# Probability-value products in halves of 256 queries, spread over the groups of scores

### What is the reference?

```python
q = _rope(split_heads(x @ Wq + bq))
k = _rope(split_heads(x @ Wk + bk))
v = split_heads(x @ Wv + bv)
scores = jnp.einsum('bhqd,bhkd->bhqk', q, k) / np.sqrt(D_K)
probs = jax.nn.softmax(scores, axis=-1)
attn = jnp.einsum('bhqk,bhkd->bhqd', probs, v)
```

### What was edited?

Each tile's products are cut into two halves, of query columns 0 to 255 and 256 to 511. A table (`HALVES_BY`) says how many of a block's 64 halves have been issued behind each group: where the kernel before issued a whole tile (4 products) or none, there are now one or two halves (4 or 8 products of half the columns). A block's first halves stand behind group 3's scores and not behind group 2's. The semaphore that counts multiplied tiles (`pv_s`) is raised by a tile's second half. `room_free`, the ring and the exponentials stay as they are.

```diff
--- before.py
+++ after.py
@@ -56,6 +56,8 @@
 SIZES = (4, 3, 3, 3, 4, 3, 3, 3, 3, 3) * 4
 NGRP = len(SIZES)
 FIRST = tuple(sum(SIZES[:n]) for n in range(NGRP))
+SPREAD = (1, 2, 4, 6, 7, 9, 10, 12, 14, 15)
+HALVES_BY = (0,) + tuple(16 * (n // 10) + SPREAD[n % 10] for n in range(1, NGRP - 1)) + (2 * KT,)
 RINGS = (0, 4, 7, 11)
 RING = 14
 ACC = 7
@@ -763,12 +765,14 @@
                                        q_sb[j][0:QKROWS, h, :], start=True, stop=True)
                 mm.then_inc(sc_s, 1)
 
-            def products(par, t):
-
+            def half_products(par, t, half):
+
+                cols = slice(half * (CH // 2), (half + 1) * (CH // 2))
                 for h in range(GH):
-                    mm = pe.matmul(ps[VW * h:VW * (h + 1), ACC, :], v_sb[par][:, t, h * VW:(h + 1) * VW], prob[:, place(t * GH + h), :],
-                                   start=(t == 0), stop=(t == KT - 1))
-                mm.then_inc(pv_s, 1)
+                    mm = pe.matmul(ps[VW * h:VW * (h + 1), ACC, cols], v_sb[par][:, t, h * VW:(h + 1) * VW], prob[:, place(t * GH + h), cols],
+                                   start=(t == 0 and half == 0), stop=(t == KT - 1), skip_group_check=True)
+                if half == 1:
+                    mm.then_inc(pv_s, 1)
 
             def block_of_queries(u, loaded, gg, par, j, after):
 
@@ -779,17 +783,17 @@
                     pe.wait_ge(exp_s, u * NGRP + (n - 1 + AHEAD))
                     scores(n, par, j)
                     if n >= 2 or after:
-                        for t in tiles_done(n - 2):
-                            if t == 0:
+                        for i in halves_after(n - 2):
+                            if i == 0:
                                 pe.wait_ge(v_in[par], (gg // 2 + 1) * 16)
                                 pe.wait_ge(o_s, u + 1)
-                            products(par, t % KT)
+                            half_products(par, i // 2, i % 2)
 
             def last_products(gg, par):
                 pe.wait_ge(exp_s, (gg + 1) * NC * NGRP + AHEAD)
                 for n in (NGRP - 2, NGRP - 1):
-                    for t in tiles_done(n):
-                        products(par, t)
+                    for i in halves_after(n):
+                        half_products(par, i // 2, i % 2)
 
             def attention(run):
                 for g in range(NG):
@@ -1421,6 +1425,13 @@
     return range(before // GH, now // GH)
 
 
+def halves_after(n):
+
+    n %= NGRP
+    before = HALVES_BY[n - 1] if n else 0
+    return range(before, HALVES_BY[n])
+
+
 def room_free(n):
 
     return tile_of(n - 4) if n >= 4 else tile_of(n - 4 + NGRP) - KT
```

### What does the profiler show before the change?

One profiled execution on the slowest core, in us unless ns is written; L12 is line 12 of the kernel. 1 busy time (PEld: TensorE's weight loads), 2 busy tenths in 40 slices (PEclk: granted clock), 3 DMA queues, 4 the chain that ended last, 5 costly groups with the idle time before them and its releaser, 6 DMA issues.

```text
span 2992.6 us, 64901 instructions
## 1 busy us (share of the span) xinstructions
PE 2686.0 (90%) x27180; PEld 1110.9 (37%) x27180; DVE 811.4 (27%) x1721; ACT 2069.8 (69%) x1553; POOL 176.9 (6%) x86
## 2 busy tenths in 40 slices
PE   6999796969696999999899999899999999989977
PEld 3555443434342333333333333333333333333336
DVE  4555657575663001000010001000100010000137
ACT  2233102020305999989899999899999999989951
POOL 2111003030303000000000000000000000000011
PEclk9999897979798999999999999999999999999999
DMA  3000103030316500000500000320000000000222
GB/s 115 28 28 28 42 8 120 14 113 14 98 28 141 82 11 17 14 11 11 82 19 10 11 15 16 44 48 11 17 14 11 11 18 12 11 11 17 93 75 71
DMA packets 101095, 115.22 MB, mean 39 GB/s; under 512 B 12427, under 2 KB 79257, under 8 KB 100761
## 3 DMA queue, kind: packets, MB, share of 16 engines
q1 hardware_dynamic: 99530, 110.21, 15.0%
q10 hardware_dynamic: 1302, 1.05, 0.1%
HBM read 68.78 MB, written 42.43 MB: 37 GB/s over the span
## 4 chain that ended last, share of the span: by engine, by line
PE 51%; ACT 27%; DVE 10%; issue 9%; ACTq 1%; DMA 1%; SPq 0%; DVEq 0%; POOL 0%; POOLq 0%
ACT room L978 26%; PE ps L762 19%; PE ps L769 13%; PE ps L548 7%; PE ps L693 6%; PE ps L622 2%; PE ps L529 2%; DVE room L1280 1%; PE ps L662 1%; ACT room L852 1%; DVE room L1079 1%; PE ps L831 1%; DVE room L1123 1%; DVE ln_stats L1058 1%; DVE room L1332 1%
## 5 line engine op out<-in xcount | busy, mean ns | idle before, releaser
L978 ACT ACTIVATE room<-ps 128x1536 f32<-128x1536 f32 (+1 forms) x1280 | 1857.7, 1539 | 102.1 <-PE ps L762 95.8
L762 PE MATMUL ps<-room 99*32 99x512 bf16 x16384 | 1127.1, 383 | 106.3 <-issue 37.1
L769 PE MATMUL ps<-room 128*32 128x512 f32 x8192 | 1076.3, 598 | 15.2 <-DVE room L1332 7.3
L762 PEld LDWEIGHTS ps<-room 99*32 99x32 bf16 x16384 | 406.2, 96 | 1075.0 <-ACT room L978 635.5
L1332 DVE COPY room<-ps 128x512 f32<-128x512 f32 x32 | 22.1, 692 | 1797.0 <-PE ps L769 1797.0
L852 ACT ACTIVATE room<-ps 128x1024 f32<-128x1024 f32 (+2 forms) x81 | 74.4, 933 | 562.3 <-PE ps L529 534.4
L548 PE MATMUL ps<-room 128*128 128x512 f32 x640 | 305.9, 635 | 49.5 <-DVE room L1216 27.8
L769 PEld LDWEIGHTS ps<-room 128*32 128x32 f32 x8192 | 250.4, 111 | 242.5 <-DVE room L1332 17.7
L693 PE MATMUL ps<-room 128*128 128x512 f32 x512 | 227.3, 601 | 8.4 <-DVE room L1265 8.4
L548 PEld LDWEIGHTS ps<-room 128*128 128x128 f32 x640 | 128.2, 205 | 211.6 <-issue 178.5
L529 PE MATMUL ps<-ident,room 128*128 128x128 f32 (+2 forms) x650 | 102.3, 311 | 91.2 <-DVE room L1079 49.7
(11 more groups left out here) (125 smaller groups left out, 1031.3 us busy)
## 6 DMA issues: line engine op xcount, KB each, us to landing
room<-q_parts SPq DMA_DIRECT2D x192, 64.0 KB
room<-k_parts SPq DMA_DIRECT2D x24, 384.0 KB
room<-in_L_attn_x SPq DMA_DIRECT2D x16, 512.0 KB, 3.9
v_scratch<-room SPq DMA_DIRECT2D x8, 1024.0 KB, 4.6
room<-v_scratch SPq DMA_DIRECT2D x8, 1024.0 KB, 12.3
attn_scratch<-room SPq DMA_DIRECT2D x256, 32.0 KB, 1.6
room<-attn_scratch SPq DMA_DIRECT2D x16, 512.0 KB, 6.9
k_parts<-room SPq DMA_DIRECT2D x48, 128.0 KB, 3.4
```

Source lines behind the costliest of these rows:

```text
L762: mm = pe.matmul(ps[VW * c:VW * (c + 1), bank_of(n) + i, :], k_sb[par][0:QKROWS, h, keys], q_sb[j][0:QKROWS, h, :], start=True, stop=True)
L769: mm = pe.matmul(ps[VW * h:VW * (h + 1), ACC, :], v_sb[par][:, t, h * VW:(h + 1) * VW], prob[:, place(t * GH + h), :], start=(t == 0), sto ...
L978: act.activation(prob[:, ring:ring + SIZES[n], :], ps[:, bank:bank + SIZES[n], :], ACT.Exp, scale=DK ** -0.5).then_inc(exp_s, 1)
```

### How fast was the old version?

| what | value |
|---|---|
| median of 3 executions | 2992.1 us (2991.11 to 2994.87) |
| the profiled execution: its time, its span | 2994.45 us, 2992.6 us |
| PE busy over the span | 2686.0 us (90%) |
| ACT busy | 2069.8 us (69%) |
| DVE busy | 811.4 us (27%) |
| mean granted TensorE clock | 0.955 |
| exponentials, line 978, all 1280 | 1857.7 us busy, 102.1 us idle before them |
| scores, line 762, 16384 matmuls | 1127.1 us busy |
| products, line 769, 8192 matmul instructions | 1076.3 us busy |
| the chain that ended last | PE 51%, ACT 27%, DVE 10%, issue 9% |

### What happened to the run time?

Run time went up by 1.4%.

The changed kernel takes 3030.9 us (median of 4, 3029.89 to 3036.24) against 2991.6 us (median of 4, 2988.59 to 2994.87) of the kernel before: 1.0135 times as long, with a 95% interval of 1.0117 to 1.0152. It is 39 us slower. The profiled span grew by 37.3 us, from 2992.6 to 3029.9.

The account below looks back on a forecast made before the run. ScalarE was taken to set the pace within a block; waits of 31 us less 11 at the edges gave 20 us more, 43 at the high end. A little over the former made 3015 us, range 2982 to 3045.

Parts of the forecast that it names:

- ScalarE's pace: Within a block: 40 exponentials run 58.10 us without a gap; a small group advances time by 1.37 us, a large one by 1.79.
- the new wait: Groups 7, 8 and 12 and so on, 11 a block: exponentials wait for a half; 1.0 us a block, 31 in all.
- 31 - 11 = 20 us: Whole kernel: 31 us lost to added waits less 11 us gained at block edges, 20 us more at the low end.
- The chain it gave: From the end of exponential n-2 through scores, products and a half back to ScalarE: 1.36 us, where 1.28 are there.
- The loss of 0.26 us in ten groups: Inside a block: 0.07 us late in groups 7 and 12, and TensorE itself 0.12 us late in group 8.
- evening out gains nothing inside a block: Inside a block: TensorE keeps up with little to spare while ScalarE sets the pace, so evening TensorE's work gains nothing.
- the edge: At a block's edge: first products a group later hide VectorE's copy and ScalarE's 0.35 us idle; 32 x 0.35 = 11 us less.
- this lateness of TensorE at group 8: In group 8 TensorE comes 0.12 us late itself, since scores and a whole tile take 1.52 us.
- The high end of the sum: If the half's signal takes 0.1 us longer, waits cost nearly 55 us in all, and the sum is 43 us more.

### Why was the prediction right in its direction, and where its sum was off?

The forecast was slower, 3015 us, with a range of 2982 to 3045; 3030.9 us was measured.

**The main cause of the outcome.** Two costs, of about equal size. First, the new order of the products: an exponential overwrites places of a ring of probabilities, and with the products spread in halves the last half that reads these places comes one group later, behind the exponential's own scores. In the trace of the changed kernel that half ends 0.49 us after the scores, and the exponential of group 12 starts 0.02 us behind it. With the same halves issued in the old order the kernel took 3009.7 us, so the new order, the late release less what it gains, costs the other 21 us to 3030.9; with the loads of keys and values spaced out on both sides it costs 23 us (3007.8 against 2985.0). With a ring of five groups in place of four, in which no exponential waits for a half, the changed kernel fell to 2992.2 us and its clean blocks from 59.09 to 57.65 us; that is more than the late release cost, and how much of the rest is evened work and how much the larger ring itself was not measured. Second, halves double the product instructions: in the old order, without any late release, they made the kernel 17 us slower than the kernel before, and in the traces the first blocks of the groups of heads took 16.9 us more. 21 and 17 us make 38 of the 39.

**Right: ScalarE's pace and the new wait.** The prediction said that three exponentials in ten (7, 8 and 12) would wait for a half behind their own scores, and that this outweighs the gain at a block's edge, where the first products no longer wait for VectorE's copy. It added up 31 - 11 = 20 us for the two; 21 to 23 us were measured for the new order alone. The chain it gave was 0.05 us from the exponential to the scores, 0.66 to the products, 0.60 for the half and 0.05 back, 1.36 us. The trace of the changed kernel has 1585.47 to 1585.51, to 1586.17, to 1586.83 and to 1586.85: 0.04, 0.66, 0.66 and 0.02, in sum 1.38 us. The loss of 0.26 us in ten groups was right in size too: each later ten of a clean block lost 0.26.

**Off, though it cancelled: where the 0.26 lie.** It was split as 0.07 us in group 12 and 0.19 in groups 7 and 8. Measured are 0.17 in group 12 and 0.10 in groups 7 and 8. A small group's pace was taken as 1.37 us from 58.10 us and 40 exponentials, as if none was late. The start-to-start times of the kernel before say 1.33, with 1.42 and 1.51 for groups 7 and 8 of each later ten: TensorE was already 0.27 us late there. So group 12 had less room than was thought, and groups 7 and 8 had less left to lose.

**Wrong: evening out gains nothing inside a block.** For the same reason. An unbroken line in the timeline, 40 exponentials in 58.10 us, was read as ScalarE being saturated. But neighbours can overlap by 0.12 us (1.45 less 1.33), so an exponential that starts late uses up that overlap first, and the timeline prints neither that nor the small gap behind it. With the ring wait removed, blocks of evenly spread halves took 57.65 us, less than the 58.24 us of the old order with its edge improved; that difference includes whatever the larger ring gives by itself, which was not measured.

**Mis-sized: the edge.** It was put at 32 times 0.35, 11 us. With the first tile moved one group later and nothing else, the kernel took 2987.5 us, 5.5 less, and a clean block 0.21 us less. Exponential 3 came 0.48 us sooner after exponential 2, but exponential 4 came 0.18 us later after 3, and 7 0.10 us later after 6. The tile now stands behind group 3's scores, the two take TensorE 1.52 us, and so group 4's scores are late. The prediction had priced this lateness of TensorE at group 8 (0.12 us, where its own 1.52 less 1.37 gives 0.15), and not at the groups behind the moved tile.

**Missing from the sum: the instruction stream.** Two halves were priced as the streaming time of one tile, and so it is: halves cost 0.09 us a block. Left out was that TensorE then goes through its instructions faster. In clean blocks of the trace, 16,384-byte packets on the instruction queue come some 9.5 us apart before and 7.3 us after. While the next group's keys and values are loaded the DMA engines are fully busy (share 1.02 to 1.12), the spacing grows to about 20 us before and 18 after, and TensorE runs dry: 3.90 us of stop before, 6.56 after, each ended 1.8 us after the late packet had landed, and after the change a second stop of 2.02 us. With these loads cut and spaced out, the changed kernel took 3007.8 us, the kernel before 2979.8, and halves in the old order 2985.0; the first blocks of the second and third group took 59.3, 58.2 and 58.3 us each, and the stops there were gone. So of the stream's 17 us spaced loads remove 12 and leave 5, and 2 of these 5 lie in the very first block, where the loads stayed in a burst. The Trainium skill (Runtime: NRT & Kernel Launch, Instruction fetch mechanics) says that each sequencer fetches its instructions in blocks of 16 KiB, 256 instructions, over a DMA queue of its own while it executes. The trace agrees: 62 more packets of 16,384 bytes are the 1.02 MB more on the instruction queue. The same section calls this fetch hidden by the issue floor; here it was not, by the stops above.

**The range.** The high end of the sum, 3035 us (2992 + 43), stood for a signal of the half that takes 0.1 us longer. That the time came near it was luck: the exponential started 0.02 us after the half, and the instruction stream, which the sum had no term for, made up the difference.

**Left open.** The very first block took 65.4 us before and 69.0 after, and stayed at 65.4 and 69.7 where the loads were to be spaced out. Its stop (3.22 us before, 5.27 after, 5.77 with the loads spaced) looks like the others: the next group's early keys, reached late, were still issued within 2.2 us, and DMA share was 1.07 around the stop. No run spaced them there. The first block of the last group, beside which no further keys are loaded, took 58.2 us before and 60.8 after. There the granted clock was 0.5 (1.2 GHz) for 3.4 us, from 3.1 us into the block; so it was with the first tile moved alone (60.1 us), and not in the kernels whose block took 57.7 to 58.3 us. Why the clock fell in some and not in the others was not tested. What the halves cost in the two blocks at a loop's end differs among traces by a few us either way and was not isolated.

### What carries over to other kernels?

When work is moved later in a schedule, list each buffer that it frees and each instruction that waits for it, and add up what the engine now does ahead of the next piece, at the start of a block too; one ring place freed one step later can cost more than the evened load gives, and a ring one group deeper shows whether that is so. Read saturation from start-to-start times, since a timeline that joins neighbours hides a start that is 0.1 us late. Cutting instructions in two is not free though the columns are the same: look for bursts of loads during straight-line code, and at the spacing of the instruction queue's packets; spacing such loads out made even the kernel before 13 us faster.

### What did the runs show of the hardware?

- Loads of data hold up TensorE's instructions. With DMA share at 1.02, the instruction queue's packets came 18 us apart in place of 7.3, and TensorE stood still for 6.56 us, waiting for nothing that the profile shows. With the same bytes in 20 spaced pieces, DMA share 0.57, packets came at most 9.6 us apart and it did not stand still in that stretch.
- A stop costs more than its length. Behind the stop at 1456 us the granted clock was 0.64 over the window 1463 to 1471 us and 0.79 over the next, 1.2 GHz for parts of both, and exponentials waited another 1.11 and 1.06 us for scores there. Paced, the clock stayed at 1.00 through the same stretch.
- A float32 product of 128 keys by 32 columns keeps its streaming rate when cut from 512 to 256 columns. 16 instructions take 1.04 us where 8 took 1.03, their weight loads 0.77 us where 8 took 0.34, still hidden.
